# One elementwise subtraction of a chunked LSTM moved from VectorE to GpSimd

## Chip, cores and metric

One NeuronCore of a Trainium2 chip. The metric is the device time of one execution in microseconds (us), lower is better; for the kernel before it is the median of three runs.

## What is computed

The input x has 10000 rows of 128 features. It goes through a graph layer over a dense 10000 x 10000 matrix and then through an LSTM with an attention-like sum behind it. Cut to what matters here:

```python
x = x + relu(adj @ (item_feat @ W_item.T + b_item) + layernorm(x) @ W_user.T + b_user)
u = layernorm(x)                       # the LSTM's input, 10000 time steps in one sequence
for t in range(10000):
    i, f, g, o = split(u[t] @ W_ih.T + b_ih + b_hh + h @ W_hh.T)
    c = sigmoid(f) * c + sigmoid(i) * tanh(g)
    h = sigmoid(o) * tanh(c)
g = argmax(h @ W_lin.T + b_lin)        # 0 or 1 for each time step
w = g * h
x = x + 2 * h + (cumsum(w) - w) * fw_att + (sum(w) - cumsum(w)) * bw_att
```

All values are float32.

## The kernel before

Features lie on the 128 partitions, time steps along the free dimension. Waits and counts on semaphores are written by hand; each engine runs its own list of instructions in order.

**First stage.** 20 blocks of 500 rows: the matrix comes in from HBM, is split into a high and a low part (ScalarE and VectorE), and TensorE multiplies. GpSimd computes one power for each layernorm. Its end is when `u` (the LSTM's input, with W = 48 zero columns ahead of it) is complete, which `u_ready` counts up to NB = 20. The first stage is not touched by the change.

**Second stage.** The sequence of 10000 time steps is cut into K = 250 chunks of L = 40. All chunks advance together, one column of 250 for each step, and each chunk starts W = 48 steps early so that its state has settled when its own rows begin. There are thus STEPS = 88 steps: 48 warm-up steps and 40 main ones. `ds(m, K, L)` is 250 elements with a stride of 40, the column of `u` for step m.

In step n the work is this:

- TensorE (`lstm`, L624): for each of four gates three matmuls with the input, from `u_hi` and `u_lo` (L636 to L638), done ahead of time, and after H is there one multiplication for each gate, recorded as two matmuls, with `wh` (L641). Gate results lie in PSUM, `psZ`, in two sets that alternate.
- ScalarE (`lstm`, L476): the tanh of the gates into `gt` (L481), five instructions as one gate is done in halves; then `input_hi(n + 2)` (L474), which rounds the input column of step n + 2 to `u_hi`; then `th`, the tanh of C in halves (L485, L487). In a main step also `scale_run` (L493), which writes `run_c`.
- VectorE (`lstm`, L858): `input_lo(n + 1)` (L855), `u_lo = u - u_hi`; then `fc` (L864), `ig` in halves (L868), `C` in halves (L872), in a main step `gate` for the row before (L843, `gh`), then `H` in halves (L879), and in a main step `own_term` (L850).
- GpSimd (`chunk_sum`, L352), in main steps alone: `run = run + gh` (L357), `both = own + run_c` (L363), `y = x1 + both` (L365). `x1` and `y` are read and written with the stride of 40, the others lie without a stride.

`u_hi` and `u_lo` have two buffers, for even and odd steps. TensorE waits with its input matmuls of step n for `u_lo_ready` at n - 1, and the count begins at m = 2, since the columns 0 and 1 are made ahead of the loop.

Behind the steps come a check of the states at the chunk borders, a scan over the chunks' sums, and 25 pieces of `y` that get the chunk's shift and go out.

Of the kernel before, what the change touches and what calls it, by code (L numbers as in the profile page):

```python
# [29 lines left out]
NB = 20  # L30
# [20 lines left out]
K = 250  # L51
L = N // K
W = 48
STEPS = W + L
# [16 lines left out]
def program(nc, xT, itemT, adj_main, adj_tail, w_itemT, b_item, w_userT, b_user, w_ihT, w_hhT,  # L71
            b_ih, b_hh, w_linT, b_lin, fw, bw, out):
    f32 = mybir.dt.float32
    f32r = mybir.dt.float32r
    i32 = mybir.dt.int32
    ALU = mybir.AluOpType
    ACT = mybir.ActivationFunctionType
    ds = bass.ds
# [4 lines left out]
    with ctx:  # L83
        def sb(name, shape, dt=f32, where=ctx):
            return where.enter_context(nc.sbuf_tensor(name, shape, dt))
# [4 lines left out]
        def sem(name):  # L90
            return ctx.enter_context(nc.semaphore(name))


        u = sb("u", [P, W + N])
# [28 lines left out]
        first = ExitStack()  # L123
# [31 lines left out]
        u_hi = sb("u_hi", [P, 2, XC], f32r)  # L155
        u_lo = sb("u_lo", [P, 2, XC], f32r)
# [53 lines left out]
        u_ready = sem("u_ready")  # L210
        x1_back = sem("x1_back")
        zeroed = sem("zeroed")
        u_hi_ready = sem("u_hi_ready")
        first_lo_ready = sem("first_lo_ready")
        u_lo_ready = sem("u_lo_ready")
# [45 lines left out]
        def by_pool(f):  # L261

            return f % 3 == 2

        def chunks_of(t, f):

            return t[:, f * OW:(f + 1) * OW].rearrange("p (k l) -> p k l", l=L)

        def shift_of(f):
            k = OW // L  # L270
            return shift[:, f * k:(f + 1) * k].unsqueeze(2).to_broadcast([P, k, L])
# [58 lines left out]
        @block.gpsimd  # L330
        def _(pool):
            pool.memset(ident[:, :], 0.0).then_inc(const_ready, 1)
            pool.memset(centre[:, :], -1.0 / HID).then_inc(const_ready, 1)
            pool.memset(ones[:, :], 1.0).then_inc(const_ready, 1)
            pool.memset(minus_half[:, :], -0.5).then_inc(const_ready, 1)
            pool.memset(inv_rows[:, :], 1.0 / HID).then_inc(const_ready, 1)
            pool.memset(u[:, 0:W], 0.0).then_inc(const_ready, 1)
            pool.wait_ge(const_ready, 6)
            for m, d in ((ident, 1.0), (centre, 1.0 - 1.0 / HID)):
                pool.affine_select(out=m[:, :], in_=m[:, :], compare_op=ALU.not_equal, fill=d,  # L340
                                   base=0, pattern=[[-1, P]], channel_multiplier=1)\
                    .then_inc(const_ready, 1)

            def inv_std(m):
                pool.wait_ge(ln_eps, m + 1)
                pool.tensor_tensor(rstd[:, :], var[:, :], minus_half[0:SW, :].to_broadcast([SW, SUB]),  # L346
                                   ALU.pow).then_inc(ln_rstd, 1)

            with nc.gpsimd.Fori(0, 2 * NB) as m:  # L349
                inv_std(m)  # L350

            def chunk_sum(s, par, first=False):  # L352
                pool.wait_ge(gated, s + 1)
                if not first:
                    pool.wait_ge(run_ready, s + 1)
                    pool.wait_ge(run_c_ready, s)
                pool.tensor_tensor(run[:, 1 - par, :], run[:, par, :], gh[:, par, :], ALU.add)\  # L357
                    .then_inc(run_ready, 1)
                pool.wait_ge(run_c_ready, s + 1)
                pool.wait_ge(own_ready, s + 1)  # L360
                if not first:
                    pool.wait_ge(y_ready, s)
                pool.tensor_tensor(both[:, :], own[:, :], run_c[:, :], ALU.add).then_inc(both_ready, 1)  # L363
                pool.wait_ge(both_ready, s + 1)
                pool.tensor_tensor(y[:, ds(s, K, L)], x1[:, ds(s, K, L)], both[:, :], ALU.add)\  # L365
                    .then_inc(y_ready, 1)

            pool.memset(run[:, 0, :], 0.0).then_inc(run_ready, 1)
            pool.wait_ge(x1_back, 16)
            pool.wait_ge(run_ready, 1)  # L370
            chunk_sum(0, 0, first=True)
            with nc.gpsimd.Fori(1, L // 2) as i:
                chunk_sum(2 * i - 1, 1)
                chunk_sum(2 * i, 0)
            chunk_sum(L - 1, (L - 1) % 2)

            pool.wait_ge(y_ready, L)
            pool.wait_ge(shift_ready, 1)
            for f in range(OUTS):
                if by_pool(f):  # L380
                    pool.tensor_tensor(chunks_of(y, f), chunks_of(y, f), shift_of(f), ALU.add)\
                        .then_inc(out_ready_p, 1)
# [307 lines left out]
        def _(dve):  # L690
# [147 lines left out]
            def gate(s, par, first=False):  # L838
                dve.wait_ge(d_ready, s + 1)
                if not first:  # L840
                    dve.wait_ge(run_ready, s)
                    dve.wait_ge(own_ready, s)
                dve.scalar_tensor_tensor(gh[:, par, :], psZ[:, 4 * par + GATES[-1], XC:XC + K], thr[:, 0:1],  # L843
                                         H[:, 1 - par, :], ALU.is_gt, ALU.mult).then_inc(gated, 1)

            def own_term(s, par, first=False):
                dve.wait_ge(gated, s + 1)
                if not first:
                    dve.wait_ge(both_ready, s)
                dve.scalar_tensor_tensor(own[:, :], gh[:, par, :], mbw[:, 0:1], H[:, 1 - par, :],  # L850
                                         ALU.mult, ALU.add).then_inc(own_ready, 1)

            def input_lo(m, par):
                dve.wait_ge(u_hi_ready, m + 1)
                dve.tensor_tensor(u_lo[:, par, 0:K], u[:, ds(m, K, L)], u_hi[:, par, 0:K].bitcast(f32), ALU.subtract)\  # L855
                    .then_inc(u_lo_ready, 1)

            def lstm(n, par, boundary=False, last_row=None, first=False, lo=True):  # L858

                halves = ((0, KH), (KH, K))  # L860
                if lo:
                    input_lo(n + 1, 1 - par)
                dve.wait_ge(t_ready, 5 * n + 1)
                dve.scalar_tensor_tensor(fc[:, :], gt[:, 1, :], 1.0, C[:, :], ALU.add, ALU.mult)\  # L864
                    .then_inc(parts, 1)
                for x, (a, b) in enumerate(halves):
                    dve.wait_ge(t_ready, 5 * n + 3 + x)
                    dve.scalar_tensor_tensor(ig[:, a:b], gt[:, 0, a:b], 1.0, gt[:, 2, a:b], ALU.add, ALU.mult)\  # L868
                        .then_inc(parts, 1)
                for x, (a, b) in enumerate(halves):  # L870
                    dve.wait_ge(parts, 3 * n + 2 + x)
                    dve.scalar_tensor_tensor(C[:, a:b], fc[:, a:b], 0.5, ig[:, a:b], ALU.mult, ALU.add)\  # L872
                        .then_inc(c_ready, 1)
                if last_row is not None:
                    gate(last_row, 1 - par, first)
                dve.wait_ge(t_ready, 5 * n + 5)
                for x, (a, b) in enumerate(halves):
                    dve.wait_ge(th_ready, 2 * n + 1 + x)
                    dve.scalar_tensor_tensor(H[:, 1 - par, a:b], gt[:, 3, a:b], 1.0, th[:, a:b], ALU.add, ALU.mult)\  # L879
                        .then_inc(bound if boundary else h_ready, 1)  # L880
                if boundary:
                    dve.wait_ge(bound, 2)
                    dve.memset(C[:, 0:1], 0.0).then_inc(zeroed, 1)
                    dve.memset(H[:, 0, 0:1], 0.0).then_inc(h_ready, 2)
                    dve.wait_ge(zeroed, 2)
                    dve.wait_ge(h_ready, 2 * n + 3)
                    dve.tensor_copy(C0[:, :], C[:, :]).then_inc(zeroed, 1)
                    dve.tensor_copy(H0[:, :], H[:, 0, :]).then_inc(zeroed, 1)
                if last_row is not None:
                    own_term(last_row, 1 - par, first)  # L890

            lstm(0, 0, lo=False)
            lstm(1, 1)
            with nc.vector.Fori(1, W // 2 - 1) as i:
                lstm(2 * i, 0)
                lstm(2 * i + 1, 1)
            lstm(W - 2, 0)
# [1 line left out]
            dve.wait_ge(wd_ready, 2)  # L899
            lstm(W, 0)  # L900
            lstm(W + 1, 1, last_row=0, first=True)
            with nc.vector.Fori(1, L // 2 - 1) as i:
                lstm(W + 2 * i, 0, last_row=2 * i - 1)
                lstm(W + 2 * i + 1, 1, last_row=2 * i)
            lstm(STEPS - 2, 0, last_row=L - 3)
            lstm(STEPS - 1, 1, last_row=L - 2, lo=False)
            dve.wait_ge(h_ready, 2 * STEPS + 1)
            gate(L - 1, 1)
            own_term(L - 1, 1)
# [114 lines left out]
```

## Time and profile before

| | |
|---|---|
| time of the kernel, median of 3 runs | 1589.83 us (1588.7 to 1590.46) |
| profiled execution: its time | 1589.83 us |
| profiled execution: its span | 1587.5 us |
| VectorE busy | 1298.7 us (82%) |
| ScalarE busy | 1140.5 us (72%) |
| TensorE busy (matmul) | 1488.2 us (94%) |
| GpSimd busy | 191.9 us (12%) |

Busy times are sums over the whole span, and the two stages differ: a share of the whole says little about a step. In rows of the trace PE is TensorE's matmul, PEld its load of weights, DVE VectorE, ACT ScalarE, POOL GpSimd. L is the line of the kernel. A row with x2 is two instructions of one kind run together, its time from the start of the first to the end of the second. What stands in brackets is how long the engine had been idle ahead of the row, and who ended that.

### The profile page before, as it was taken

The numbers are of one execution on the slowest core, as the hardware profiler recorded it, in microseconds if no ns is written. First come the engines' busy times: TensorE is split into PE (matmuls) and PEld (weight loads), VectorE is DVE, ScalarE is ACT, GpSimd is POOL, SyncE is SP. The second block draws the span as 40 slices with busy tenths as digits, with TensorE's granted clock in tenths as the row PEclk, the third lists the DMA queues.
The fourth block names the chain that finished last, engine by engine and source line by source line (L and its number), as shares of the span: only waits on it lengthen the run. The fifth ranks groups of instructions, "written<-read, shape, count | busy, mean of one in ns | idle before, by whom it ended". The sixth has DMA issues, their size and how long they took to land.

```text
span 1587.5 us, 25527 instructions
## 1 busy us (share of the span) xinstructions
PE 1488.2 (94%) x7104; PEld 1232.3 (78%) x7104; DVE 1298.7 (82%) x2135; ACT 1140.5 (72%) x1786; POOL 191.9 (12%) x181
## 2 busy tenths in 40 slices
PE   6999999999999999999999999999988988888882
PEld 5878887888878888778888887888867877777771
DVE  5998888878888888888887888888875666699997
ACT  4677777777777777777777777777765666666661
POOL 0000000000000000000000000000000000055555
PEclk9999999999999999999999999999998999999996
DMA  9789999999999999999999999999963000000003
GB/s 373 267 309 360 365 359 354 358 370 357 353 357 346 376 358 345 352 359 352 365 354 367 356 357 356 349 373 359 348 235 130 0 0 0 0 0 0 0 0 129
DMA packets 70071, 426.61 MB, mean 269 GB/s; under 512 B 8674, under 2 KB 17698, under 8 KB 69540
## 3 DMA queue, kind: packets, MB, share of 16 engines
q1 hardware_dynamic: 68320, 425.12, 70.8%
q10 hardware_dynamic: 1732, 1.24, 0.3%
q8 instruction: 11, 0.18, 0.0%
q14 instruction: 8, 0.07, 0.0%
HBM read 416.09 MB, written 10.24 MB: 269 GB/s over the span
## 4 chain that ended last, share of the span: by engine, by line
issue 79%; DVE 7%; PE 7%; ACT 5%; DVEq 0%; POOL 0%; ACTq 0%; POOLq 0%
PE psZ L641 7%; DVE H L879 2%; ACT gt L481 2%; ACT u_hi L474 1%; DVE own L850 1%; ACT th L487 1%; DVE fc L864 1%; DVE y L989 1%; DVE ig L868 1%; ACT th L485 1%; DVE C L872 1%; DVE u_lo L855 0%; POOL rstd L346 0%; POOLq L349 0%; ACTq L484 0%
## 5 line engine op out<-in xcount | busy, mean ns | idle before, releaser
L723 DVE TENSOR_TENSOR a_lo<-raw,a_hi 128x1000 fp32r<-128x1000 f32 (+1 forms) x800 | 908.0, 1181 | 132.3 <-ACT a_hi L433 129.0
L433 ACT ACTIVATE a_hi<-raw 128x1000 fp32r<-128x1000 f32 (+1 forms) x800 | 803.3, 1028 | 207.0 <-PE psG L567 184.2
L565 PE MATMUL psG<-a_hi,item_hi 128*128 128x500 f32 (+1 forms) x1580 | 637.0, 403 | 11.7 <-DVE a_lo L723 11.5
L567 PE MATMUL psG<-a_hi,item_lo 128*128 128x500 f32 (+1 forms) x1580 | 615.9, 390 | 0.0
L566 PE MATMUL psG<-a_lo,item_hi 128*128 128x500 f32 (+1 forms) x1580 | 613.7, 388 | 0.0
L565 PEld LDWEIGHTS psG<-a_hi,item_hi 128*128 128x128 f32 (+1 forms) x1580 | 296.9, 188 | 93.1 <-DVE a_lo L723 22.8
L567 PEld LDWEIGHTS psG<-a_hi,item_lo 128*128 128x128 f32 (+1 forms) x1580 | 298.0, 189 | 61.4
L566 PEld LDWEIGHTS psG<-a_lo,item_hi 128*128 128x128 f32 (+1 forms) x1580 | 297.9, 189 | 60.7 <-issue 4.4
L481 ACT ACTIVATE gt<-psZ 128x250 f32<-128x250 f32 (+1 forms) x440 | 137.5, 338 | 110.0 <-PE psZ L641 102.7
L346 POOL TENSOR_TENSOR rstd<-var,minus_half 125x4 f32<-125x4 f32 x40 | 75.3, 1883 | 1112.4 <-DVE var L707 1112.4
L641 PE MATMUL psZ<-H,wh 128*128 128x250 f32 x704 | 172.2, 388 | 25.4 <-DVE H L879 24.8
L641 PEld LDWEIGHTS psZ<-H,wh 128*128 128x128 f32 x704 | 127.6, 191 | 50.6 <-DVE H L879 38.4
L636 PE MATMUL psZ<-u_hi,wx_hi 128*128 128x256 f32 x352 | 119.2, 339 | 18.3 <-DVE gh L843 15.9
L637 PE MATMUL psZ<-u_lo,wx_hi 128*128 128x256 f32 x352 | 98.9, 281 | 0.0
L638 PE MATMUL psZ<-u_hi,wx_lo 128*128 128x256 f32 x352 | 98.7, 280 | 0.0
L636 PEld LDWEIGHTS psZ<-u_hi,wx_hi 128*128 128x128 f32 x352 | 66.9, 190 | 28.1 <-DVE gh L843 23.5
L868 DVE SCALAR_TENSOR_TENSOR ig<-gt 128x125 f32<-128x125 f32 x176 | 63.5, 402 | 20.6 <-ACT gt L481 20.6
L864 DVE SCALAR_TENSOR_TENSOR fc<-gt,C 128x250 f32<-128x250 f32 x88 | 47.8, 543 | 33.6 <-ACT gt L481 33.5
L694 DVE BATCH_NORM_STATS2 moments<-psT 125x6 f32<-125x128 f32 x160 | 35.6, 285 | 44.2 <-PE psT L534 44.2
L879 DVE SCALAR_TENSOR_TENSOR H<-gt,th 128x125 f32<-128x125 f32 x176 | 52.9, 342 | 21.8 <-ACT th L485 21.7
L637 PEld LDWEIGHTS psZ<-u_lo,wx_hi 128*128 128x128 f32 x352 | 67.0, 190 | 1.8
L638 PEld LDWEIGHTS psZ<-u_hi,wx_lo 128*128 128x128 f32 x352 | 66.7, 189 | 0.0
(96 smaller groups left out, 823.5 us busy)
## 6 DMA issues: line engine op xcount, KB each, us to landing
raw<-in_adj_main SPq DMA_DIRECT2D x360, 1000.0 KB, 5.7
raw<-in_adj_main SPq DMA_DIRECT2D x40, 750.0 KB, 4.1
x_copy<-xb SPq DMA_DIRECT2D x20, 250.0 KB, 5.3
x<-x_copy SPq DMA_DIRECT2D x1, 5000.0 KB, 15.5
out<-y SPq DMA_DIRECT2D x25, 200.0 KB, 2.1
xb<-in_xT SPq DMA_DIRECT2D x18, 250.0 KB, 5.3
u<-in_itemT SPq DMA_DIRECT2D x3, 1024.0 KB, 18.7
u<-in_itemT SPq DMA_DIRECT2D x1, 904.0 KB, 24.2
```

Of the source, the lines that this page charges most:

```text
L433: nc.scalar.activation(a_hi[:, s % CUT, 0:n], raw[:, r % RAW, at:at + n], ACT.Copy)\
L481: nc.scalar.activation(gt[:, q, a:b], psZ[:, 4 * par + q, a:b], ACT.Tanh).then_inc(t_ready, 1)
L565: pe.matmul(bank, w_hi, hi, start=(c == 0), stop=False)
L566: pe.matmul(bank, w_hi, lo, start=False, stop=False)
L567: last = pe.matmul(bank, w_lo, hi, start=False, stop=(c == CH))
L636: pe.matmul(bank, w_hi, u_hi[:, par, :], start=True, stop=False)
L637: pe.matmul(bank, w_hi, u_lo[:, par, :], start=False, stop=False)
L638: pe.matmul(bank, w_lo, u_hi[:, par, :], start=False, stop=False)
L641: pe.matmul(psZ[:, 4 * par + q, 0:K], wh[:, q * HID:(q + 1) * HID], H[:, par, :], start=False, stop=True).then_inc(z_ready, 1)
L723: dve.tensor_tensor(a_lo[:, s % CUT, 0:n], raw[:, r % RAW, at:at + n], a_hi[:, s % CUT, 0:n].bitcast(f32), ALU.subtract).then_inc(lo_ready, 1)
L868: dve.scalar_tensor_tensor(ig[:, a:b], gt[:, 0, a:b], 1.0, gt[:, 2, a:b], ALU.add, ALU.mult)\
L879: dve.scalar_tensor_tensor(H[:, 1 - par, a:b], gt[:, 3, a:b], 1.0, th[:, a:b], ALU.add, ALU.mult)\
```

## The change

The subtraction `u_lo = u - u_hi` of a step's input is taken out of VectorE's list and put into GpSimd's. VectorE's loops get a simpler form, as the first and the last step no longer differ. On GpSimd 48 of them stand ahead of the memset of `run` and the wait for `x1`; the other 38 stand in front of the three sums of the same step. Operands and shapes are the same. On VectorE step n made column n + 1; on GpSimd the operation follows as soon as ScalarE has made `u_hi` of that column, in ScalarE's step m - 2 for column m.

```diff
@@ GpSimd
+            def input_lo(m, par):
+
+                pool.wait_ge(u_hi_ready, m + 1)
+                pool.tensor_tensor(u_lo[:, par, 0:K], u[:, ds(m, K, L)], u_hi[:, par, 0:K].bitcast(f32),
+                                   ALU.subtract).then_inc(u_lo_ready, 1)
+
+            pool.wait_ge(u_ready, NB)
+            with nc.gpsimd.Fori(0, W // 2) as i:
+                input_lo(2 * i + 2, 0)
+                input_lo(2 * i + 3, 1)
             pool.memset(run[:, 0, :], 0.0).then_inc(run_ready, 1)
             pool.wait_ge(x1_back, 16)
             pool.wait_ge(run_ready, 1)
+            input_lo(W + 2, 0)
+            input_lo(W + 3, 1)
             chunk_sum(0, 0, first=True)
-            with nc.gpsimd.Fori(1, L // 2) as i:
+            with nc.gpsimd.Fori(1, L // 2 - 1) as i:
+                input_lo(W + 2 * i + 2, 0)
                 chunk_sum(2 * i - 1, 1)
+                input_lo(W + 2 * i + 3, 1)
                 chunk_sum(2 * i, 0)
-            chunk_sum(L - 1, (L - 1) % 2)
+            for s in range(L - 3, L):
+                chunk_sum(s, s % 2)
@@ VectorE
-            def input_lo(m, par):
-                dve.wait_ge(u_hi_ready, m + 1)
-                dve.tensor_tensor(u_lo[:, par, 0:K], u[:, ds(m, K, L)], u_hi[:, par, 0:K].bitcast(f32), ALU.subtract)\
-                    .then_inc(u_lo_ready, 1)
-
-            def lstm(n, par, boundary=False, last_row=None, first=False, lo=True):
+            def lstm(n, par, boundary=False, last_row=None, first=False):
 
                 halves = ((0, KH), (KH, K))
-                if lo:
-                    input_lo(n + 1, 1 - par)
                 dve.wait_ge(t_ready, 5 * n + 1)
...
-            lstm(0, 0, lo=False)
-            lstm(1, 1)
-            with nc.vector.Fori(1, W // 2 - 1) as i:
+            with nc.vector.Fori(0, W // 2 - 1) as i:
                 lstm(2 * i, 0)
                 lstm(2 * i + 1, 1)
...
-            with nc.vector.Fori(1, L // 2 - 1) as i:
+            with nc.vector.Fori(1, L // 2) as i:
                 lstm(W + 2 * i, 0, last_row=2 * i - 1)
                 lstm(W + 2 * i + 1, 1, last_row=2 * i)
-            lstm(STEPS - 2, 0, last_row=L - 3)
-            lstm(STEPS - 1, 1, last_row=L - 2, lo=False)
```

## Rows read from the trace of the kernel before

**Rows 1.** The page's first line, the whole span.

```profile
span 1587.5 us, 25527 instructions
```

**Rows 2.** Table by stretches: busy us (x instructions) per engine, granted clock, DMA share, GB/s.

```profile
core 0: us, PE busy (x) PEld busy (x) DVE busy (x) ACT busy (x) POOL busy (x), PEclk, DMA share, GB/s
1210.00:1300.00 90.00, 80.91 (x483) 71.87 (x481) 57.47 (x193) 61.47 (x194) 0.00 (x0) 1.00 0.00 0
...
1400.00:1550.00 150.00, 130.00 (x728) 113.14 (x728) 142.76 (x333) 101.19 (x299) 87.44 (x100) 1.00 0.00 0
```

**Rows 3.** Timeline of a warm-up step: start, duration, engine, line, operation, idle before.

```profile
1304.16 1.95 PE L641 MATMUL psZ<-H,wh 128*128 128x250 f32 x8 [0.38 <-DVE H L879]
1304.31 0.64 DVE L855 TENSOR_TENSOR u_lo<-u,u_hi 128x250 fp32r<-128x250 f32 x1 [0.21 <-issue]
1304.89 1.65 ACT L481 ACTIVATE gt<-psZ 128x250 f32<-128x250 f32 x5 [1.11 <-PE psZ L641]
1305.30 0.42 DVE L864 SCALAR_TENSOR_TENSOR fc<-gt,C 128x250 f32<-128x250 f32 x1 [0.35 <-ACT gt L481]
...
1306.04 0.49 DVE L868 SCALAR_TENSOR_TENSOR ig<-gt 128x125 f32<-128x125 f32 x2 [0.32 <-ACT gt L481]
...
1306.43 0.70 ACT L474 ACTIVATE u_hi<-u 128x250 fp32r x1
...
1307.02 0.31 ACT L485 ACTIVATE th<-C 128x125 f32<-128x125 f32 x1
...
1307.36 0.49 DVE L879 SCALAR_TENSOR_TENSOR H<-gt,th 128x125 f32<-128x125 f32 x2 [0.43 <-ACT th L485]
...
1307.90 1.95 PE L641 MATMUL psZ<-H,wh 128*128 128x250 f32 x8 [0.38 <-DVE H L879]
```

**Rows 4.** The chain of waits in 1200 to 1215 us, by line.

```profile
by line: PE psZ L641 45.7%; issue 17.5%; DVE H L879 10.4%; ACT u_hi L474 8.3%; ACT gt L481 7.3%; ACT th L485 7.1%; ACT th L487 3.4%; ACTq L484 1.1%; ACTq L478 0.7%; ACTq L500 0.5%; DVEq L878 0.3%
```

**Rows 5.** Timeline of VectorE, GpSimd and ScalarE in main steps.

```profile
1463.61 0.47 DVE L879 SCALAR_TENSOR_TENSOR H<-gt,th 128x125 f32<-128x125 f32 x2
...
1463.85 0.81 POOL L357 TENSOR_TENSOR run<-run,gh 128x250 f32<-128x250 f32 x1 [1.28 <-DVE gh L843]
...
1464.01 0.93 DVE L850 SCALAR_TENSOR_TENSOR own<-gh,mbw,H 128x250 f32<-128x250 f32 x1
...
1464.86 0.63 DVE L855 TENSOR_TENSOR u_lo<-u,u_hi 128x250 fp32r<-128x250 f32 x1
...
1465.07 0.94 POOL L363 TENSOR_TENSOR both<-own,run_c 128x250 f32<-128x250 f32 x1 [0.41 <-issue]
1465.41 0.87 DVE L864 SCALAR_TENSOR_TENSOR fc<-gt,C 128x250 f32<-128x250 f32 x1
...
1467.71 0.48 DVE L843 SCALAR_TENSOR_TENSOR gh<-psZ,thr,H 128x250 f32<-128x250 f32 x1
...
1468.11 1.03 DVE L879 SCALAR_TENSOR_TENSOR H<-gt,th 128x125 f32<-128x125 f32 x2
...
1468.27 0.72 POOL L357 TENSOR_TENSOR run<-run,gh 128x250 f32<-128x250 f32 x1 [1.05 <-DVE gh L843]
...
1469.92 1.64 ACT L481 ACTIVATE gt<-psZ 128x250 f32<-128x250 f32 x5 [1.42 <-PE psZ L641]
...
1549.71 1.03 DVE L879 SCALAR_TENSOR_TENSOR H<-gt,th 128x125 f32<-128x125 f32 x2
```

**Rows 6.** Timeline of the last step: VectorE beside GpSimd, no u_lo.

```profile
1555.73 0.71 POOL L363 TENSOR_TENSOR both<-own,run_c 128x250 f32<-128x250 f32 x1 [0.41 <-issue]
1555.93 0.79 DVE L864 SCALAR_TENSOR_TENSOR fc<-gt,C 128x250 f32<-128x250 f32 x1 [0.34 <-ACT gt L481]
1556.63 0.84 POOL L365 TENSOR_TENSOR y<-x,both 128x250 f32 x1 [0.19 <-POOL both L363]
1556.67 0.94 DVE L868 SCALAR_TENSOR_TENSOR ig<-gt 128x125 f32<-128x125 f32 x1
```

**Rows 7.** Timeline: GpSimd's start behind an end of ScalarE.

```profile
1395.17 0.49 ACT L493 ACTIVATE run_c<-run,dfb 128x250 f32<-128x250 f32 x1
...
1395.70 0.72 POOL L357 TENSOR_TENSOR run<-run,gh 128x250 f32<-128x250 f32 x1 [1.32 <-ACT run_c L493]
```

## The prediction, as written before the change was timed

> **What bounds the kernel now.** I read the page first for the span [rows 1], then a table by stretches to see which engines a recurrent step fills [rows 2], then the timeline of one warm-up step and of two main steps in order of start. The change touches only the recurrent steps, so the first stage is left out of the argument.
>
> There are 88 recurrent steps: 48 warm-up steps and 40 main ones. In a warm-up step [rows 3] each engine hands on to the next. TensorE starts the eight H matmuls at 1304.16, ScalarE the gate tanhs at 1304.89, VectorE fc, ig and C, ScalarE th, VectorE H, and TensorE starts again at 1307.90: a period of 3.74 us. The reader is to see two things. First, ScalarE is without a pause from 1304.89 to the end of th (gates 1.65, u_hi 0.70, th), so u_hi lies on the path; the chain of waits agrees, it has u_hi with 8.3% of its stretch and has no u_lo at all [rows 4]. Second, VectorE's u_lo (0.63) fills a hole: it ends at 1304.95, and fc then still sits idle 0.35 us until the first gate is there.
>
> In a main step GpSimd adds its three sums (run, both, y). Two H groups 18 steps apart (1468.11 and 1549.71) give 81.60/18 = 4.53 us a step [rows 5]. VectorE is busy 142.76 of 150 us and GpSimd 87.44; the warm-up has 57.47 of 90 and 0 [rows 2]. The extra 0.8 us is mostly two engines blocking each other, and that decides this case.
>
> **How VectorE and GpSimd block each other.** fc reads two tiles of SBUF and takes 0.42 alone [rows 3]. Beside "both", which starts at 1555.73, it takes 0.79 and ends at 1556.72, so its own 0.42 began at 1556.30, 0.57 after "both" started; it is as if VectorE had stood still until then [rows 6]. An ig half (0.28 alone) beside y takes 0.94: it moved from 1557.33 on, 0.70 after y's start at 1556.63 [rows 6]. y itself had been held by fc for the first 0.09. own takes 0.93 beside run, and the pair of H halves takes 1.03 where run's request falls between them (H 1468.11, run 1468.27), against 0.47 where run comes after the second half was sent (H 1463.61, run 1463.85) [rows 5]. So the one that asks first is served, and the other waits for most of its length. By the Trainium skill (SBUF — State Buffer, "Who interferes with whom") a VectorE instruction with two SBUF inputs contends with a GpSimd instruction that reads SBUF, and the later one is blocked for the whole of the first. The rows agree in direction, but release VectorE 0.14 us before GpSimd's reported end (0.57 of 0.71).
>
> **The change, part by part.**
>
> Removed: 86 VectorE instructions u_lo (0.63 each), 48 in steps 0 to 47 and 38 later. In the warm-up each is hidden by the wait for the gates (0.35 of idle is left after it), so taking it away gives nothing there. In the main step at 1464.86 fc follows u_lo with no idle (1465.41) [rows 5]; what the free slot gives there is part of the sum for the main steps below.
>
> Added: 86 GpSimd instructions of the same form. None like it is in the trace. The nearest is y: it reads one tile with a stride and one without, as u_lo does, and takes 0.84 [rows 6]; "both", without a stride, takes 0.71. I take y's 0.84. VectorE is then released 0.57 (from "both") to 0.84 (all of it) after its start; I take 0.57 + 0.19 = 0.76, the 0.19 being a little more than the 0.13 between 0.84 and 0.71, because the ig row gives 0.94 + 1556.67 - 0.28 - 1556.72 = 0.61 of reading by y after fc let go, against 0.42 to 0.43 for "both" when its 0.15 of start is taken off.
>
> Moved: the time of the operation. It used to wait on VectorE behind H; now GpSimd waits for u_hi alone and starts the moment that it is there. u_hi ends at 1307.13 [rows 3]. GpSimd starts 0.04 after ScalarE's end in the one row there is (run after run_c, 1395.66 to 1395.70) [rows 7], 0.13 after VectorE's (own 1464.94, both 1465.07) [rows 5]; I take 0.10, so 1307.23. H asks at 1307.36 and is on the path. GpSimd is first. VectorE is released at 1307.23 + 0.76 = 1307.99, and H is late by 0.63. Should H ask first after all, u_lo falls between its halves, and H grows as the 1.03 pair did, 1.03 - 0.47 = 0.56 plus the 0.19 of the stride: 0.75. Only a start more than 0.21 later than H's first half (after the second is sent) costs nothing, that is 0.44 after the end of u_hi. The same happens in each of steps 0 to 48, since u_hi, th and H keep their distances: 49 x 0.63 = 30.9 us (bounds 0 and 49 x 0.75 = 36.8).
>
> By that page's rule, with all of 0.84 held, H would be late by 0.71 and the 49 steps by 34.8 us; the sum here doesn't use it.
>
> Main steps 49 to 85 (37 of them). I count from the start G of the gate tanhs. u_hi ends at G + 2.24 (1307.13 - 1304.89) [rows 3], GpSimd's u_lo starts at 2.34, lets VectorE go at 3.10 and is reported done at 3.18. H asks at about 2.5, starts at 3.10, and would send its second half 0.2 later, at 3.30. run stands behind u_lo in GpSimd's queue; gh, which it needs, is long done, so it asks at 3.18, before the second half, and the H pair takes 1.03 as in the row of 1468.11. H ends at 4.13, and the gates start 0.78 later (H end 1469.14, gates 1469.92) [rows 5]: a period of 4.91, against 4.53. The freed 0.63 on VectorE lets "both" and y read sooner, but I find ig and th ready before 3.10, behind the same wait of H, so it buys nothing. Loss: 37 x 0.38 = 14.1 us. Bounds: if the second half beats run, the pair takes 0.47 and the period is 4.35, a gain of 37 x 0.18 = 6.7; if one more GpSimd read (0.43) falls ahead of C or ig and isn't covered, 5.34, a loss of 30.0. I take 4.91, since the order 3.18 before 3.30 comes out of the rows, narrow as it is.
>
> gh isn't held by GpSimd in what I read (0.48 at 1467.71, with one SBUF input, the other in PSUM). TensorE needs u_lo of step n+2 only behind the eight H matmuls of step n+1 (1.95 from 1304.16 [rows 3]), over 2 us after it is done: no wait. The longest wait added is GpSimd's own: input_lo(n+2) stands in front of chunk_sum, so run, both and y of that step and through them own, gh of the next and run_c are queued behind u_hi; u_hi is ready before gh, so the wait alone delays none. The memset of run and the wait for x1 move behind the warm-up's 48 operations; run is needed first in step 49, and x1's load is issued before step 0. The loops rearranged on VectorE issue the same other instructions. The last two steps and the tail stay.
>
> **Sum.** 30.9 + 14.1 = 45.0 us. The profiled execution has a span of 1587.5 and took 1589.83, so 2.3 lie around the span, and 1589.83 is the median of the three runs too. 1587.5 + 45.0 + 2.3 = 1634.8 us, forecast 1635.
>
> **Rivals.**
> *Only the warm-up loses.* The main steps hold the same number of reads after as before, u_lo being moved from one side of a shared resource to the other, so their period could stay near 4.53. For it: busy shares there are near full already. Against: the place is worse, ahead of H. 1587.5 + 30.9 + 2.3 = 1621. With the second H half ahead of run, 1614. Chance 0.17.
> *The main steps lose more.* GpSimd would issue four operations a step (0.84 + 0.72 + 0.94 + 0.84 = 3.34 us) with hand-overs between them, and comes near the period itself; one read more on the path makes the period 5.34: 1587.5 + 30.9 + 30.0 + 2.3 = 1651. Chance 0.15.
> *GpSimd comes too late for H.* If its wake-up after ScalarE took over 0.44 us, u_lo would read while TensorE works, and cost nothing: 1590 (1583 to 1596 with the main steps). Against it the 0.04 and 0.13 above. Chance 0.05.
> *Faster.* The one mechanism is the slot behind own in the main steps: "both" starts at 1465.07 while u_lo still holds VectorE until 1465.49, so it could read some 0.3 earlier, and fc and y after it. At 0.2 to 0.3 saved in 37 steps that gives 7 to 11 us, and needs u_lo to cost nothing at H in both phases: 1579 to 1583. It decides only if H is late by less than 0.2 in the warm-up. Chance 0.06.
> The forecast has 0.57.
>
> **Range and chances.** The forecast's own bounds: warm-up 26 to 36, main 8 to 18, so 1624 to 1644. The range reaches down to the first rival and up to the second: 1606 to 1653. A time within 0.2% (3.2 us) is about what a measurement can't tell from no change. Faster by more 0.07, within 0.04, slower by more 0.89.
>
> **What would show it.** H in the warm-up as two halves of 1.1 to 1.2 us in all rather than 0.49, with GpSimd's u_lo starting 0.04 to 0.15 after the end of u_hi, period 4.37; fc in the warm-up at the same distance from the gates (0.41), with idle before it in place of u_lo; in the main steps run directly behind u_lo and the H pair long in every step, period 4.9, no longer two steps of different length. It would be wrong if GpSimd's u_lo were much shorter or later than y's rows say, if VectorE's halves both got ahead of it, or if TensorE, with more idle per step, lost the granted clock of 1.00 that it has in both stretches [rows 2]; I give that last no price, as its busy share stays above three quarters.

## The result, and the profile after

The changed kernel takes 1634.55 us (median of 3 runs, 1634.08 to 1634.62) against 1589.83: 44.7 us more. The ratio is 1.0277 with a 95% interval of 1.0257 to 1.0298; it counts two more runs of the kernel, the shortest 1631.73 us. Its profiled execution has a span of 1632.3 us, 44.8 more than that of before, and took 1634.17.

The table by stretches of the changed kernel, same columns as [rows 2]:

```profile
1210.00:1300.00 90.00, 68.82 (x414) 61.22 (x412) 50.49 (x146) 52.55 (x166) 17.48 (x21) 1.00 0.00 0
...
1440.00:1590.00 150.00, 123.62 (x675) 104.72 (x673) 116.31 (x277) 90.15 (x276) 96.41 (x123) 1.00 0.00 0
```

No engine is fuller than before, except GpSimd. TensorE does 414 matmuls in the 90 us of warm-up where it did 483. The granted clock is 1.00 in these stretches of both kernels, so TensorE's longer pauses cost no clock there.

The timeline of a warm-up step of the changed kernel, which answers to [rows 3]:

```profile
1305.00 1.65 ACT L496 ACTIVATE gt<-psZ 128x250 f32<-128x250 f32 x5 [1.73 <-PE psZ L656]
...
1305.41 0.42 DVE L872 SCALAR_TENSOR_TENSOR fc<-gt,C 128x250 f32<-128x250 f32 x1 [1.19 <-ACT gt L496]
...
1306.54 0.69 ACT L489 ACTIVATE u_hi<-u 128x250 fp32r x1
...
1307.14 0.30 ACT L500 ACTIVATE th<-C 128x125 f32<-128x125 f32 x1
...
1307.41 0.83 POOL L371 TENSOR_TENSOR u_lo<-u,u_hi 128x250 fp32r<-128x250 f32 x1 [3.53 <-ACT u_hi L489]
...
1307.47 1.11 DVE L887 SCALAR_TENSOR_TENSOR H<-gt,th 128x125 f32<-128x125 f32 x2 [0.43 <-ACT th L500]
...
1308.64 1.96 PE L656 MATMUL psZ<-H,wh 128*128 128x250 f32 x8 [1.00 <-DVE H L887]
...
1309.36 1.65 ACT L496 ACTIVATE gt<-psZ 128x250 f32<-128x250 f32 x5 [1.73 <-PE psZ L656]
```

Three things are to be seen. GpSimd's u_lo starts at 1307.41, 0.06 ahead of H. The pair of H halves takes 1.11 in place of 0.49. Everything behind it is late by the difference: TensorE's pause before the H matmuls has grown from 0.38 to 1.00, ScalarE's before the gates from 1.11 to 1.73. fc still comes 0.41 behind the gates; the time that u_lo's removal freed on VectorE is now idle (0.35 became 1.19). The period is 4.37 (nine gate starts between 1300 and 1340), against 3.74.

The timeline of a main step of the changed kernel, which answers to [rows 5]:

```profile
1502.65 1.65 ACT L496 ACTIVATE gt<-psZ 128x250 f32<-128x250 f32 x5 [1.89 <-PE psZ L656]
...
1503.07 0.42 DVE L872 SCALAR_TENSOR_TENSOR fc<-gt,C 128x250 f32<-128x250 f32 x1 [0.80 <-ACT gt L496]
...
1503.31 0.88 POOL L365 TENSOR_TENSOR y<-x,both 128x250 f32 x1 [0.19 <-POOL both L363]
...
1503.81 0.72 DVE L876 SCALAR_TENSOR_TENSOR ig<-gt 128x125 f32<-128x125 f32 x2 [0.32 <-ACT gt L496]
...
1504.85 0.47 DVE L858 SCALAR_TENSOR_TENSOR gh<-psZ,thr,H 128x250 f32<-128x250 f32 x1
...
1505.08 0.85 POOL L371 TENSOR_TENSOR u_lo<-u,u_hi 128x250 fp32r<-128x250 f32 x1 [0.89 <-ACT u_hi L489]
...
1505.24 1.56 DVE L887 SCALAR_TENSOR_TENSOR H<-gt,th 128x125 f32<-128x125 f32 x2
...
1505.89 0.76 POOL L357 TENSOR_TENSOR run<-run,gh 128x250 f32<-128x250 f32 x1
...
1506.72 0.47 DVE L865 SCALAR_TENSOR_TENSOR own<-gh,mbw,H 128x250 f32<-128x250 f32 x1
...
1507.33 0.72 POOL L363 TENSOR_TENSOR both<-own,run_c 128x250 f32<-128x250 f32 x1 [0.68 <-issue]
...
1507.58 1.64 ACT L496 ACTIVATE gt<-psZ 128x250 f32<-128x250 f32 x5 [1.89 <-PE psZ L656]
```

H now takes 1.56 us in every step: it waits for u_lo, and its second half waits again for run, which stands right behind u_lo in GpSimd's queue (1505.89) and asks before the half is sent. In exchange own (0.47), "both" (0.72) and fc (0.42) no longer hold each other up, where they took 0.93, 0.94 and 0.87 in the step of [rows 5]. None of that is on the path. All steps are alike, 4.92 us, where before they took 4.02 and 5.05 by turns, as the starts of the gates show in the kernel before (timeline of ScalarE):

```profile
1460.86 1.64 ACT L481 ACTIVATE gt<-psZ 128x250 f32<-128x250 f32 x5 [1.41 <-PE psZ L641]
...
1464.86 1.65 ACT L481 ACTIVATE gt<-psZ 128x250 f32<-128x250 f32 x5 [0.83 <-PE psZ L641]
```

The next gates start at 1469.92 [rows 5].

Where the 44.8 us of span lie: the last VectorE instructions ahead of the steps and the last H, first in the kernel before (timeline of VectorE):

```profile
1194.41 1.18 DVE L835 TENSOR_TENSOR u_lo<-u,u_hi 128x250 fp32r<-128x250 f32 x2
...
1558.52 0.47 DVE L879 SCALAR_TENSOR_TENSOR H<-gt,th 128x125 f32<-128x125 f32 x2
```

The same two of the changed kernel:

```profile
1195.30 1.18 DVE L850 TENSOR_TENSOR u_lo<-u,u_hi 128x250 fp32r<-128x250 f32 x2
...
1602.83 0.47 DVE L887 SCALAR_TENSOR_TENSOR H<-gt,th 128x125 f32<-128x125 f32 x2
```

That is 364.1 and 407.5 us: the steps have 43.4 of the 44.8. The rest is 0.9 in the untouched first stage and 0.5 behind the steps. Counted from gate start to gate start, steps 0 to 48 took 184.8 us before and 214.5 after, 29.7 more, and steps 49 to 86 took 171.8 and 185.6, 13.8 more.

### The profile page after: what moved, and what is told of

Its sections match the earlier page's. It is cut to its first block, busy times and chain, and to the rows that moved or that the text cites. A ratio compares the mean times of both kernels' runs of the same rounds, so it can differ in the third digit from the quotient of the medians.

```text
span 1632.3 us, 25593 instructions
## 1 busy us (share of the span) xinstructions
PE 1493.0 (91%) x7104; PEld 1233.8 (76%) x7104; DVE 1281.2 (78%) x2049; ACT 1136.2 (70%) x1786; POOL 250.6 (15%) x267
## 4 chain that ended last, share of the span: by engine, by line
issue 79%; PE 9%; DVE 6%; ACT 4%; DVEq 1%; POOL 0%; ACTq 0%; POOLq 0%
PE psZ L656 8%; DVE H L887 3%; ACT gt L496 2%; ACT u_hi L489 1%; ACT th L500 1%; DVE y L993 1%; DVE ig L876 1%; DVE C L880 0%; DVEq L900 0%; POOL rstd L346 0%; DVEq L908 0%; POOLq L349 0%; DVEq L871 0%; DVE gh L858 0%; ACTq L499 0%
## 5 line engine op out<-in xcount | busy, mean ns | idle before, releaser
L887 DVE SCALAR_TENSOR_TENSOR H<-gt,th 128x125 f32<-128x125 f32 x176 | 113.0, 681 | 21.4 <-ACT th L500 21.3
L872 DVE SCALAR_TENSOR_TENSOR fc<-gt,C 128x250 f32<-128x250 f32 x88 | 37.3, 424 | 91.7 <-ACT gt L496 91.7
L371 POOL TENSOR_TENSOR u_lo<-u,u_hi 128x250 fp32r<-128x250 f32 x86 | 72.2, 839 | 216.9 <-ACT u_hi L489 216.9
L876 DVE SCALAR_TENSOR_TENSOR ig<-gt 128x125 f32<-128x125 f32 x176 | 52.0, 337 | 28.1 <-ACT gt L496 28.1
```

## The experiments

The theory is the one of the prediction: a VectorE operation with two SBUF inputs and a GpSimd operation that reads SBUF exclude each other, and the one that asks first is served. The rivals are that the subtraction is dear on GpSimd wherever it stands (its length, its signals), that any work of GpSimd there holds VectorE, and that in the full main steps only the number of reads counts.

**One part alone, the warm-up.** The 48 subtractions that stand ahead of the memset of run are on GpSimd, the 38 others on VectorE as before. The main lines, against the changed kernel:

```diff
@@ GpSimd, main steps
-            input_lo(W + 2, 0)
-            input_lo(W + 3, 1)
             chunk_sum(0, 0, first=True)
-            with nc.gpsimd.Fori(1, L // 2 - 1) as i:
-                input_lo(W + 2 * i + 2, 0)
+            with nc.gpsimd.Fori(1, L // 2) as i:
                 chunk_sum(2 * i - 1, 1)
-                input_lo(W + 2 * i + 3, 1)
                 chunk_sum(2 * i, 0)
...
@@ VectorE, main steps
...
+                lstm(W + 2 * i, 0, last_row=2 * i - 1, lo=True)
+                lstm(W + 2 * i + 1, 1, last_row=2 * i, lo=True)
```

> One part alone: the 48 warm-up subtractions stand on GpSimd, the 38 main ones stay on VectorE as before. Blocking theory (VectorE and GpSimd can't both read SBUF for an operation with two SBUF inputs, the one that asks first is served): the warm-up period is 4.37 us, the main period 4.53, time 1589.8 + 49 x 0.63 = 1620.7 us, within 3. Rival (the two parts act on each other, or the loss is a one-off at the seam): not near 1621.

Measured 1616.12 us (1614.76 to 1617.54), ratio 1.0161, interval 1.0144 to 1.0178; the profiled execution took 1617.54. The warm-up period is 4.37, as expected. The time is 4.6 below the 1620.7 expected, outside the 3 allowed. The main steps, whose code is that of before, took 4.46 each in place of 4.53 on average, which is 2.6 of it. Most of the rest is in the warm-up: up to the gates of step 49 it lost 29.0 us in place of 30.9. Of that 0.6 is a miscount, as 48 of the operations stand on GpSimd in this kernel and the expectation reckoned with 49. Timeline of VectorE and GpSimd in two main steps:

```profile
1457.42 0.47 DVE L889 SCALAR_TENSOR_TENSOR H<-gt,th 128x125 f32<-128x125 f32 x2
...
1457.66 0.82 POOL L357 TENSOR_TENSOR run<-run,gh 128x250 f32<-128x250 f32 x1 [1.09 <-DVE gh L853]
...
1461.89 0.47 DVE L889 SCALAR_TENSOR_TENSOR H<-gt,th 128x125 f32<-128x125 f32 x2
...
1462.05 0.90 POOL L357 TENSOR_TENSOR run<-run,gh 128x250 f32<-128x250 f32 x1 [1.01 <-DVE gh L853]
```

run starts 0.24 and 0.16 behind the start of H, and in this pattern never gets between its halves; in the kernel before, it does every second step, and there too with a recorded start 0.16 behind that of H (1468.11 and 1468.27 [rows 5]). The difference shows in run: it takes 0.90 here, as it waits for H's second half, and 0.72 there, where the second half waits. At 0.16 the race is so close that the recorded starts don't tell who comes first, although H's second half is recorded only 0.20 behind the first. So the same list of instructions has two patterns. Why this one was entered here isn't settled; what differs is the steps ahead of it.

**The other part alone, the main steps.**

```diff
@@ GpSimd
-            with nc.gpsimd.Fori(0, W // 2) as i:
-                input_lo(2 * i + 2, 0)
-                input_lo(2 * i + 3, 1)
+            pool.wait_ge(u_lo_ready, W)
@@ VectorE, warm-up
+                lstm(2 * i, 0, lo=True)
+                lstm(2 * i + 1, 1, lo=True)
```

> The other part alone: the warm-up subtractions stay on VectorE, the main ones stand on GpSimd. Blocking theory: warm-up period 3.74 us, main period 4.91, time 1589.8 + 37 x 0.38 = 1603.9 us, within 3. Rival (the main steps are full in either case, so moving one read from one side to the other changes nothing there): 1590.

Measured 1603.92 us (1602.57 to 1607.14), ratio 1.0090, interval 1.0073 to 1.0107. The periods are 3.74 in the warm-up and 4.91 in the main steps, and the time is the expected one; the rival at 1590 falls. The main part costs 14.3 us. The warm-up part costs 26.5 by the medians, and some 29 without the better pattern that its main steps fell into.

**The same operation a little later.** Only a wait is added: in the warm-up GpSimd's u_lo comes behind H.

```diff
+            def input_lo_behind_h(m, par):
+                pool.wait_ge(h_ready, 2 * m - 1)
+                input_lo(m, par)
...
             with nc.gpsimd.Fori(0, W // 2) as i:
-                input_lo(2 * i + 2, 0)
-                input_lo(2 * i + 3, 1)
+                input_lo_behind_h(2 * i + 2, 0)
+                input_lo_behind_h(2 * i + 3, 1)
```

> The change with one wait more: in the warm-up GpSimd's subtraction for column m also waits for H of step m-2, so that it reads while TensorE works on H. Blocking theory: it starts 0.1 behind the end of H, lets VectorE go 0.9 after it, ahead of fc at 1.19; the H pair takes 0.49 again, period 3.74, time 1634.6 - 30.9 = 1603.7 us. Rival (the operation costs what it costs on GpSimd, by its length or its signals, wherever it stands): the warm-up stays near 4.37 and the time near 1630 or above.

Measured 1604.30 us (1602.03 to 1607.19), ratio 1.0091, interval 1.0074 to 1.0108. Its timeline in the warm-up:

```profile
1303.51 0.49 DVE L891 SCALAR_TENSOR_TENSOR H<-gt,th 128x125 f32<-128x125 f32 x2 [0.43 <-ACT th L504]
...
1304.06 1.95 PE L660 MATMUL psZ<-H,wh 128*128 128x250 f32 x8 [0.37 <-DVE H L891]
...
1304.24 0.83 POOL L371 TENSOR_TENSOR u_lo<-u,u_hi 128x250 fp32r<-128x250 f32 x1 [2.90 <-DVE H L891]
...
1304.78 1.65 ACT L500 ACTIVATE gt<-psZ 128x250 f32<-128x250 f32 x5 [1.11 <-PE psZ L660]
...
1305.19 0.42 DVE L876 SCALAR_TENSOR_TENSOR fc<-gt,C 128x250 f32<-128x250 f32 x1 [1.19 <-ACT gt L500]
```

u_lo takes the same 0.83 on GpSimd, with the same signals, and the period is 3.74 again. It lies under TensorE's matmuls and ends at 1305.07, just ahead of fc. So 30 of the 44.7 us were not the price of the operation on GpSimd but of a start 0.8 us too early (0.06 ahead of H, here 0.73 behind its start). It starts 0.24 behind the end of H, where 0.1 was expected; that leaves it in time ahead of fc all the same.

**Writing without reading.** At the same place, GpSimd writes and does not read. The low part of the input is left out (u_lo is zero).

```diff
                 pool.wait_ge(u_hi_ready, m + 1)
-                pool.tensor_tensor(u_lo[:, par, 0:K], u[:, ds(m, K, L)], u_hi[:, par, 0:K].bitcast(f32),
-                                   ALU.subtract).then_inc(u_lo_ready, 1)
+                pool.tensor_tensor(tick[:, par:par + 1], u_hi[:, par, 0:1].bitcast(f32),
+                                   u_hi[:, par, 0:1].bitcast(f32), ALU.subtract)
+                pool.memset(fill[:, par, :], 0.0)
+                pool.memset(u_lo[:, par, 0:K].bitcast(f32), 0.0).then_inc(u_lo_ready, 1)
```

> At the same place, behind the same wait, GpSimd does not read u and u_hi: a one-column subtraction carries the wait, then two memsets of 250 columns (0.3 us each) follow, the second one into u_lo. This leaves the low part of the input out (zeros in its place). Blocking by reads: the H pair in the warm-up takes 0.49 to 0.55, its period is 3.74 to 3.80, time at or below 1592; in the main steps VectorE is rid of a read, so the period is 4.1 to 4.5. Rival (any work of GpSimd in that place holds VectorE, writes too): H pair about 1.1 in the warm-up, time 1620 to 1635.

Measured 1580.60 us (1579.02 to 1582.18), ratio 0.9941, interval 0.9924 to 0.9957. Timeline:

```profile
1303.84 0.20 POOL L373 TENSOR_TENSOR tick<-u_hi 128x1 f32<-128x1 f32 x1 [3.06 <-ACT u_hi L493]
...
1303.86 0.30 ACT L506 ACTIVATE th<-C 128x125 f32<-128x125 f32 x1
...
1303.97 0.31 POOL L375 MEMSET fill<- 128x250 f32 x1
...
1303.99 0.49 DVE L891 SCALAR_TENSOR_TENSOR H<-gt,th 128x125 f32<-128x125 f32 x2 [0.42 <-ACT th L504]
...
1304.21 0.31 POOL L376 MEMSET u_lo<- 128x250 f32 x1
```

GpSimd is busy from 1303.84 to 1304.52, right across H, and H takes 0.49. So writing 250 columns at this place doesn't hold VectorE, and what is left as the cause is the two-input read. This is the rule of the Trainium skill (SBUF — State Buffer, "Who interferes with whom") that a VectorE instruction with two SBUF inputs contends with a GpSimd instruction that reads and not with one that only writes; the row agrees. The main period is 4.28, 0.25 less than before the change: an estimate of what the subtraction costs a main step even in its old place on VectorE.

**A shorter read.** GpSimd's subtraction reads neighbouring columns of u in place of every 40th, so u_lo holds wrong values.

```diff
-                pool.tensor_tensor(u_lo[:, par, 0:K], u[:, ds(m, K, L)], ...
+                pool.tensor_tensor(u_lo[:, par, 0:K], u[:, ds(m, K)], ...
```

> The change with the subtraction on GpSimd reading 250 neighbouring columns of u in place of every 40th (u_lo then holds wrong data, so that the input's low part is not the reference's). Theory of the length of the read: GpSimd takes 0.71 as both does, H in the warm-up is late by 0.44 to 0.50 in place of 0.63, the same 0.13 to 0.19 less in main steps: 86 x 0.13 to 0.19, time 1618 to 1623 us. Rival (a fixed price for each operation or hand-over): 1634.

The expected time is missed for a reason outside the theory: the wrong values make the kernel's own check of the chunk borders fail, and it then runs all 10000 steps one by one (49815 us). The 88 chunked steps stand ahead of that in the trace and can be read. First GpSimd's timeline, then VectorE's:

```profile
1303.33 0.63 POOL L371 TENSOR_TENSOR u_lo<-u,u_hi 128x250 fp32r<-128x250 f32 x1 [3.54 <-ACT u_hi L489]
```

VectorE beside it:

```profile
1303.38 0.91 DVE L887 SCALAR_TENSOR_TENSOR H<-gt,th 128x125 f32<-128x125 f32 x2 [0.44 <-ACT th L500]
```

u_lo takes 0.63 in place of 0.83 and the H pair 0.91 in place of 1.11, both 0.20 shorter in this step. In about half of the steps u_lo takes 0.71 and the pair 1.00; why it has two lengths isn't known. The period is 4.21 in the warm-up (4.15 to 4.26) and 4.73 in main steps: 0.16 and 0.19 less, within the 0.13 to 0.19 that were expected. The loss goes with the length of the read. The stride of 40 makes up a quarter of it in the warm-up (0.16 of 0.63) and half in the main steps (0.19 of 0.39).

**The queue's order.** The main part alone on GpSimd, with run ahead of u_lo.

```diff
                 pool.tensor_tensor(run[:, 1 - par, :], run[:, par, :], gh[:, par, :], ALU.add)\
                     .then_inc(run_ready, 1)
+                if lo is not None:
+                    input_lo(lo, 1 - par)
                 pool.wait_ge(run_c_ready, s + 1)
```

> Main part alone on GpSimd, warm-up on VectorE, and in GpSimd's queue run stands ahead of u_lo of the same step. Blocking theory: run asks with or just behind H's first half, so H is late by run's read alone (0.54), u_lo then falls behind H beside own, which is not on the path to the next gates; period 4.4 to 4.7, time 1585 to 1597 us. Rival (the number of reads counts and not their order): period 4.91, time 1604.

Measured 1593.57 us (1592.42 to 1596.52), ratio 1.0030, interval 1.0020 to 1.0040; period 4.61. Timeline:

```profile
1455.00 0.88 POOL L367 TENSOR_TENSOR y<-x,both 128x250 f32 x1 [0.19 <-POOL both L365]
...
1455.08 1.15 DVE L884 SCALAR_TENSOR_TENSOR C<-fc,ig 128x125 f32<-128x125 f32 x2
...
1456.54 0.47 DVE L891 SCALAR_TENSOR_TENSOR H<-gt,th 128x125 f32<-128x125 f32 x2
...
1456.78 0.82 POOL L357 TENSOR_TENSOR run<-run,gh 128x250 f32<-128x250 f32 x1 [0.89 <-DVE gh L855]
...
1456.93 0.94 DVE L862 SCALAR_TENSOR_TENSOR own<-gh,mbw,H 128x250 f32<-128x250 f32 x1
...
1457.55 1.01 POOL L373 TENSOR_TENSOR u_lo<-u,u_hi 128x250 fp32r<-128x250 f32 x1
```

The range was met, the way there only partly: run was to fall into H, and in most steps falls behind it (here 0.24 behind H's start), so that H isn't late at all. u_lo stands beside own, as expected. Of the main part's 14.3 us some 10 are gone by exchanging two entries of a queue, with the same number of reads; the rival at 1604 falls. What is left over (4.61 against 4.53) isn't traced to one wait; in this step C takes 1.15 beside y.

**Both remedies.** All 86 on GpSimd, placed as in the last run and as in the one behind H.

> The whole change with both remedies: in the warm-up u_lo behind H of the step, in the main steps run ahead of u_lo. Blocking theory: warm-up 3.74, main as in the kernel with run first, time within 3 us of it, 1585 to 1597, so that nothing is left of the 44.7 us, though all 86 operations are on GpSimd. Rival: 1604 or more.

Measured 1592.57 us (1590.96 to 1597.16), ratio 1.0024, interval 1.0013 to 1.0036. Of 44.7 us 2.8 are left, though every operation is in the engine where the change put it; the time lies in the range expected, 1585 to 1597, but that nothing at all would be left isn't borne out, as the interval stays above 1. The warm-up is 3.74; the main steps are uneven (4.34 to 5.15, 4.64 on average). The long ones are those in which run gets between the halves of H. Timeline of VectorE and GpSimd in one:

```profile
1461.47 1.02 DVE L890 SCALAR_TENSOR_TENSOR H<-gt,th 128x125 f32<-128x125 f32 x2
...
1461.62 0.72 POOL L357 TENSOR_TENSOR run<-run,gh 128x250 f32<-128x250 f32 x1 [0.81 <-DVE gh L861]
```

The same race falls both ways in this one kernel: at 1451.98 H takes 1.02 with run 0.16 behind its start, and at 1442.78, with run again 0.16 behind, it takes 0.47 and run 0.89.

**Better than before?** The two patterns pointed to run's start against H. Two edits of the kernel before, with all u_lo on VectorE:

```diff
# first
                 pool.wait_ge(gated, s + 1)
+                if not last:
+                    pool.wait_ge(h_ready, 2 * W + 5 + 2 * s)
# second
                 pool.wait_ge(gated, s + 1)
+                pool.tensor_tensor(tick[:, par:par + 1], gh[:, par, 0:1], gh[:, par, 0:1], ALU.subtract)
```

> The kernel before (all u_lo on VectorE), with one wait more: GpSimd's run also waits for H of the step. First-come theory: every H pair takes 0.47 in place of 0.47 and 1.03 by turns, but run's read then falls beside u_lo and both comes later, onto fc and ig; the sum of reads is the same, so the period is 4.4 to 4.6 in place of 4.53 and the time 1585 to 1593 us. Rival (H alone is the path, what hits it is the whole loss): the period falls by 0.28, time 1579.

> The kernel before, with a one-column GpSimd operation ahead of run that carries run's wait for gh, so that run asks about 0.15 us later, just behind H's second half. If the order of run and of H's second half decides between the two patterns seen in main steps (4.02 and 5.05 by turns, or 4.46 each), every step is 4.46: time 1589.8 - 39 x 0.07 = 1587 us. Rival (the pattern is set by something else): 4.53 and 1590, or more for the added operation.

Measured 1587.44 us (ratio 0.9985, interval 0.9976 to 0.9994) and 1586.18 us (0.9984, 0.9975 to 0.9994). Main periods 4.48 and 4.49. Timeline of the first, VectorE:

```profile
1457.00 0.47 DVE L881 SCALAR_TENSOR_TENSOR H<-gt,th 128x125 f32<-128x125 f32 x2
1457.39 0.47 DVE L852 SCALAR_TENSOR_TENSOR own<-gh,mbw,H 128x250 f32<-128x250 f32 x1
1457.78 1.06 DVE L857 TENSOR_TENSOR u_lo<-u,u_hi 128x250 fp32r<-128x250 f32 x1
1458.77 0.87 DVE L866 SCALAR_TENSOR_TENSOR fc<-gt,C 128x250 f32<-128x250 f32 x1
```

H takes 0.47, and in this step the block has moved to u_lo (1.06) and fc (0.87). The rival (all of the loss at H comes back, 1579) falls. The first kernel is as expected, its period within 4.4 to 4.6. The second, where the one-column operation delays run a little, came out within 1 us of the 1587 expected for it, but not by the steady 4.46 that this rested on: its steps alternate between 4.41 to 4.46 and 4.51 to 4.55, 4.49 on average, between the forecast and its rival of 4.53. So "behind H or not" doesn't fix the pattern alone. Both are faster than the kernel before by some 0.15%, which is at the edge of what these runs can tell.

## Why the prediction was right

**What hid u_lo on VectorE.** The warm-up's removal was costed at nothing, with 0.35 of idle as its cover. The idle became 1.19 and fc's distance from the gates stayed 0.41. Right. The count behind it was one off, without effect: 47 of the subtractions left warm-up steps of VectorE, as step 0 had none, and 39 left later ones.

**The warm-up term.** The period rose from 3.74 to 4.37, the forecast 0.63. Over all of these steps the loss was 29.7 us, though, and not 30.9: the first step and the passage to the main steps lost less than 0.63 each. Two terms inside the 0.63 were off as well and cancelled: GpSimd started 0.18 behind the end of u_hi (1307.23 to 1307.41) and not 0.10, and it let VectorE go 0.68 after its start (1308.58 - 0.49 - 1307.41), not 0.76. H was late by 1308.09 - 1307.47 = 0.62. The margin by which GpSimd was first shrank to 0.06. The prediction had said that the order hardly mattered as long as u_lo came ahead of H's second half, and no run has tested the case in between; that the order came out as forecast owes something to luck. The Trainium skill (SBUF — State Buffer, "SBUF: two separate sides") has the one that starts first hold the shared pair of ports for the whole instruction. With all of the 0.83 held, H would have been late by 0.77, an estimate; it was late by 0.62, as VectorE was let go 0.15 ahead of GpSimd's reported end, and the measurement decides.

**The main term.** 37 x 0.38 = 14.1; the part alone cost 14.3, and in the changed kernel these steps lost 13.8. From the gate start G the step was forecast with u_lo at 2.34, run at 3.18, the end of H at 4.13 and a period of 4.91. It has 2.43, 3.24, 4.15 and 4.92. The argument that the order 3.18 before 3.30 decides was the narrowest of the prediction, and its measure was a little off: it let a request get between the halves of H up to 0.20 or 0.21 behind H's start, while a run recorded 0.16 behind lost that race in the kernel with the warm-up part alone and won it in the kernel before. The run with run ahead of u_lo shows how much hung on that queue: 0.3 us a step.

**What was said to change nothing.** The freed slot on VectorE was used ("both" 0.72 in place of 0.94, own and fc undisturbed), and it bought nothing, as ig and th then waited for the H that u_lo held. In the steps TensorE never waited for u_lo. The clock stayed.

**The sum.** 45.0 forecast, 43.4 found in the steps, 44.7 between the medians. The last tenths of the agreement are chance: the steps fell 1.6 short of the forecast, and 0.9 us came from the first stage, where nothing was changed, and 0.5 from behind the steps. And the warm-up part alone gave a time 4.6 below its forecast, for more than half because the main steps can run in another pattern; where main steps keep the list of before, a forecast is open to some 3 us from this alone, and the working didn't name it.

**The rivals.** Only the warm-up loses: no, the main part costs 14.3. The main steps lose more: no. Too late for H: this is what the added wait produces, and it gives back 30. Faster: the slot it rests on is there, worth nothing with u_lo ahead of H; with the read taken away altogether the kernel is 9 us faster, 1580.60.

## What to carry to other kernels

Before an elementwise operation goes from VectorE to GpSimd, look at which instruction VectorE will send next when GpSimd's wait ends, and whether it reads two tiles of SBUF: if it does and is on the path, the path grows by most of the moved operation (here 0.62 of 0.83 us), however idle GpSimd is. An operation that an engine's program order kept harmlessly behind the critical one loses that place when only data sets its start; one wait for the critical result gave back 30 of 44.7 us here. In main steps already full of such reads, changing who does one of them cost 14.3 us here, and exchanging two entries in GpSimd's queue gave some 10 of these back.

## What the hardware showed beyond the expected

The same main steps ran in two patterns in different kernels, 4.02 and 5.05 by turns or 4.46 each, with unchanged code in the steps: a difference of 2.6 us in all, with nothing but the steps ahead of them to cause it. In both patterns GpSimd's run starts 0.16 behind H in every second step; once it is served ahead of H's second half and once behind it. Which request comes first can't be read from starts recorded so close together.

A GpSimd subtraction of 250 columns took 0.63 or 0.71 us without a stride and 0.83 with a stride of 40 in one input, and "both", without a stride, took 0.71 to 0.94 according to who held the read. Memsets of 250 columns on GpSimd (0.31) ran beside a VectorE operation with two SBUF inputs without either being longer.
